# A decoder layer on one core: the second layer's expert results are added onto the residual rows in DRAM by the scatter

### What is the reference?

```python
x = x + attn(layernorm(x), qkv, o_proj, gamma, beta)        # x1
x = x + xattn(layernorm(x), itok, ctx, ctx, ctx)            # x2: one of 4 experts per token, by its id
x = x + ffn(layernorm(x), gate_w, w1, w2, w3)               # x3: the best 2 of 12 experts per token

# xattn: y = (silu(h @ ctx[e].T) * (h @ ctx[e].T)) @ ctx[e] for the token's expert e, 256 wide
```

### What does the change do?

The x1 rows are written to a DRAM tensor `x2_rows`, the scatters of the second layer add onto it (`compute_op=ALU.add`), and the rows read back are x2 itself. The spare rows at the end of that tensor, 14 x 128 of them, are cleared once from a tile of zeros. VectorE's sums are gone, and TensorE and the statistics wait for the read back itself. The scatters wait for the clear and for the x1 rows of their half. The third layer's scatters stay plain (`ALU.bypass`).

```diff
+            sp.wait_ge(s_warm, 3)
+            sp.dma_start(x2_dram[T:T + NT2 * P, :].rearrange("(j p) d -> p j d", p=P),
+                         zeros[:, :].rearrange("p (o d) -> p o d", o=1).to_broadcast([P, NT2, D])).then_inc(s_cleared, 16)
+
             h3_rows = h3_dram.rearrange("(c p) d -> p c d", p=P)
+            x2_rows = x2_dram[0:T, :].rearrange("(c p) d -> p c d", p=P)
             for b in range(B):
+                sp.wait_ge(s_x1, TB * (b + 1))
+                sp.dma_start(x2_rows[:, b * TB:(b + 1) * TB, :], x1_sb[:, b * TB:(b + 1) * TB, :]).then_inc(s_x1_out[b // BH], 16)
                 sp.wait_ge(s_norm[2], TB * (b + 1))
                 h2_rows = h2_dram[b // BH].rearrange("(c p) d -> p c d", p=P)
                 sp.dma_start(h2_rows[:, b % BH * TB:(b % BH + 1) * TB, :], h2_sb[:, b * TB:(b + 1) * TB, :]).then_inc(s_h2_out[b], 16)
 
-            y2_rows = y2_dram[0:T, :].rearrange("(c p) d -> p c d", p=P)
             for h in range(HALVES):
                 X2.scattered(sp, NT2H * (h + 1))
                 for t in range(h * NT // 2, (h + 1) * NT // 2):
-                    sp.dma_start(y2_sb[:, t, :], y2_rows[:, t, :]).then_inc(s_y2_in[t], 16)
+                    sp.dma_start(x2_sb[:, t, :], x2_rows[:, t, :]).then_inc(s_x2_in[t], 16)
...
                 def scatter(j):
                     pool.wait_ge(blk.s_y, j + 1)
+                    if blk is X2 and j == 0:
+                        pool.wait_ge(s_cleared, 16)
+                    if blk is X2 and j % NT2H == 0:
+                        pool.wait_ge(s_x1_out[j // NT2H], 16 * BH)
                     pool.indirect_dma_start(
                         out=blk.dst, in_=rows_out[:, j % 4, :], in_offset=None,
                         out_offset=bass.IndirectOffsetOnAxis(ap=blk.routing.dest[:, j:j + 1].bitcast(U32), axis=0),
+                        compute_op=ALU.add if blk is X2 else ALU.bypass,
                     ).then_inc(blk.s_done[j % 4], 16)
...
             dve.memset(mean_mat[:, :], 1.0 / D).then_inc(s_warm, 1)
+            dve.memset(zeros[:, :], 0.0).then_inc(s_warm, 1)
...
-            def second_residual(b):
+            def third_moments(b):
                 for t in range(b * TB, (b + 1) * TB):
-                    dve.wait_ge(s_y2_in[t], 16)
-                dve.tensor_tensor(x2_sb[:, b * TB:(b + 1) * TB, :], x1_sb[:, b * TB:(b + 1) * TB, :],
-                                  y2_sb[:, b * TB:(b + 1) * TB, :], ALU.add).then_inc(s_x2, TB)
-                dve.wait_ge(s_x2, TB * (b + 1))
+                    dve.wait_ge(s_x2_in[t], 16)
                 moments(3, x2_sb, b)
 
-            def late_sum(t):
-                dve.wait_ge(s_y2_in[t], 16)
-                dve.tensor_tensor(x2_sb[:, t, :], x1_sb[:, t, :], y2_sb[:, t, :], ALU.add).then_inc(s_x2, 1)
-
             def late_stats(t):
-                dve.wait_ge(s_x2, t + 1)
+                dve.wait_ge(s_x2_in[t], 16)
                 dve.bn_stats(stats[:, 3, t, :], x2_sb[:, t, :]).then_inc(s_stat[3], 1)
...
-                pe.wait_ge(s_x2, t + 1)
+                pe.wait_ge(s_x2_in[t], 16)
```

More of the change, by code:

```diff
@@ L62, in decoder_layer @@
         h2_dram = [nc.dram_tensor(f"h2_rows{h}", [T // HALVES, D], F32).ap() for h in range(HALVES)]
-        y2_dram = nc.dram_tensor("y2_rows", [T + NT2 * P, D], F32).ap()
+        x2_dram = nc.dram_tensor("x2_rows", [T + NT2 * P, D], F32).ap()
         h3_dram = nc.dram_tensor("h3_rows", [T, D], F32).ap()
@@ L80, in decoder_layer @@
         warm_bf = sb("warm_bf", [P, S], BF16)
+        zeros = sb("zeros", [P, D])
         qkv_sb = sb("qkv_sb", [P, 3, KD, D])
@@ L104, in decoder_layer @@
         x2_sb = x_sb
-        y2_sb = xh_sb
         y3_sb = sb("y3_sb", [P, TOPK, NT, D])
@@ L250, in decoder_layer @@
         s_h2_out = [sem(f"s_h2_out{b}") for b in range(B)]
-        s_y2_in = [sem(f"s_y2_in{t}") for t in range(NT)]
-        s_x2 = sem("s_x2")
+        s_x2_in = [sem(f"s_x2_in{t}") for t in range(NT)]
+        s_x1_out = [sem(f"s_x1_out{h}") for h in range(HALVES)]
+        s_cleared = sem("s_cleared")
         s_shift = sem("s_shift")
@@ L282, in __init__ @@
                 self.s_prod = sem(f"{tag}_prod")
-                self.s_high = sem(f"{tag}_high")
-                self.s_low = sem(f"{tag}_low")
                 self.s_prodT = sem(f"{tag}_prodT")
                 self.s_prodT_sb = sem(f"{tag}_prodT_sb")
-                self.s_rest_sb = sem(f"{tag}_rest_sb")
                 self.s_second = sem(f"{tag}_second")
@@ L294, in scattered @@
                     eng.wait_ge(self.s_done[m], 16 * len(range(m, tiles, 4)))
-        X2 = ExpertBlock("x2", R2, ctx_sb, D, D, [ctx_sb[:, k] for k in range(KD)], h2_dram, y2_dram)
+        X2 = ExpertBlock("x2", R2, ctx_sb, D, D, [ctx_sb[:, k] for k in range(KD)], h2_dram, x2_dram)
         X3 = ExpertBlock("x3", R3, w13_sb, 2 * F3, F3, [w2a_sb], [h3_dram], y3_dram)
+        X3.s_high, X3.s_low, X3.s_rest_sb = sem("x3_high"), sem("x3_low"), sem("x3_rest_sb")
         def pipeline(tiles, step):
@@ L844, in first_half @@
                 if 0 <= n < BH:
-                    second_residual(n)
+                    third_moments(n)
                 if BH <= n < 2 * BH:
@@ L867, in _ @@
             late = NT // 2
-            late_sum(late)
-            late_sum(late + 1)
             late_stats(late)
-            late_sum(late + 2)
             late_stats(late + 1)
             best_two(late)
-            late_sum(late + 3)
             late_variance(BH)
```

### Where does the old version spend its time?

How to read it: one execution, slowest core, us unless ns; L and a number is a source line. 1 busy time by engine, 2 the same in 40 slices (tenths; PEclk the granted TensorE clock), 3 DMA queues, 4 the chain that set the end, 5 groups by cost and what they waited for, 6 DMA issues and landing times.

```text
span 186.6 us, 3282 instructions
## 1 busy us (share of the span) xinstructions
PE 154.5 (83%) x880; PEld 121.4 (65%) x880; DVE 110.9 (59%) x436; ACT 69.2 (37%) x196; POOL 96.8 (52%) x117
## 2 busy tenths in 40 slices
PE   7899989976799999977699889999999988982000
PEld 5688868854688886866589557777776666661000
DVE  4555787877555667656895075665565554550264
ACT  0546736361466566523230014433433333332000
POOL 6422010165778776811143776877877778776000
PEclk9999999999999999999799999999999999999555
DMA  5899999214433337143110233323323323323595
GB/s 206 269 453 423 385 274 208 88 40 135 130 99 113 97 106 225 56 146 110 56 58 4 84 112 88 112 88 111 115 91 108 104 95 114 105 94 112 177 301 197
DMA packets 13008, 27.49 MB, mean 147 GB/s; under 512 B 2296, under 2 KB 9472, under 8 KB 12480
## 3 DMA queue, kind: packets, MB, share of 16 engines
q1 hardware_dynamic: 8320, 15.35, 24.7%
q0 software_dynamic: 3936, 10.75, 18.1%
q10 hardware_dynamic: 736, 1.19, 1.7%
HBM read 18.76 MB, written 8.52 MB: 146 GB/s over the span
## 4 chain that ended last, share of the span: by engine, by line
PE 49%; DMA 17%; POOL 12%; DVE 10%; issue 7%; SPq 2%; ACT 1%; DVEq 0%; POOLq 0%
PE bank L1045 32%; POOL y_rows L417 6%; POOL rows_in L410 5%; PE bank L1056 5%; DMA rows_in<-h_rows,r_src 4%; DMA y_rows<-rows_out,r_dest 4%; PE bank L1180 3%; DMA xh_sb<-y_rows 3%; DMA y_sb<-y_rows 3%; PE bank L1121 2%; PE bank L1191 2%; DMA x_sb<-in_x 1%; PE bank L1200 1%; PE bank L1082 1%; SPq L343 1%
## 5 line engine op out<-in xcount | busy, mean ns | idle before, releaser
L410 POOL DMA_INDIRECT rows_in<-h_rows,r_src x41 | 40.2, 981 | 18.3 <-issue 10.4
L417 POOL DMA_INDIRECT y_rows<-rows_out,r_dest x41 | 40.5, 987 | 14.4 <-issue 10.1
L1045 PE MATMUL bank<-w_sb,rowsT 128*128 x108 | 34.0, 437 | 0.8 <-DVE rowsT L719 0.6
L732 DVE TENSOR_TENSOR prod_sb<-silu_sb,bank 128x160 f32<-128x160 f32 (+1 forms) x41 | 14.6, 355 | 29.2 <-ACT silu_sb L1002 29.2
L1002 ACT ACTIVATE silu_sb<-bank 128x160 f32<-128x160 f32 (+1 forms) x41 | 13.5, 330 | 44.1 <-PE bank L1045 44.0
L1056 PE MATMUL bank<-warm_bf 128*128 128x256 bf16 x162 | 23.5, 303 | 1.2 <-DVE warm_bf L470 1.2
L1045 PEld LDWEIGHTS bank<-w_sb,rowsT 128*128 128x128 f32 x108 | 18.4, 190 | 5.6 <-issue 1.3
L1008 ACT ACTIVATE rows_out<-bank 128x256 f32<-128x256 f32 x41 | 15.7, 383 | 16.8 <-PE bank L1045 15.9
L1180 PE MATMUL bank<-ident,rows_in 128*128 128x128 f32 x82 | 16.4, 283 | 5.2 <-DMA rows_in<-h_rows,r_src 3.8
L715 DVE COPY rowsT<-bank 128x256 f32<-128x256 f32 x39 | 16.5, 422 | 7.1 <-PE bank L1180 6.6
L1056 PEld LDWEIGHTS bank<-warm_bf 128*128 128x128 bf16 x162 | 17.6, 110 | 4.6 <-DVE warm_bf L470 1.2
(11 more groups left out here) (159 smaller groups left out, 251.9 us busy)
## 6 DMA issues: line engine op xcount, KB each, us to landing
w_sb<-in_w_t SPq DMA_DIRECT2D x1, 3840.0 KB, 14.7
y_sb<-y_rows SPq DMA_DIRECT2D x8, 256.0 KB, 5.1
w2a_sb<-in_w_lo_t SPq DMA_DIRECT2D x1, 1536.0 KB, 21.8
y_sb<-in_w_hi_t SPq DMA_DIRECT2D x4, 384.0 KB, 21.9
ctx_sb<-in_ctx_t SPq DMA_DIRECT2D x1, 1024.0 KB, 6.0
h_rows<-xn_sb SPq DMA_DIRECT2D x4, 256.0 KB, 3.0
xh_sb<-y_rows SPq DMA_DIRECT2D x8, 128.0 KB, 3.2
h_rows<-h_sb SPq DMA_DIRECT2D x4, 256.0 KB, 3.0
```

Of the source, the lines that this page charges most:

```text
L410: pool.indirect_dma_start(out=rows_in[:, j % 4, :], out_offset=None, in_=blk.src[j * len(blk.src) // blk.tiles], in_offset=bass.IndirectOf ...
L417: pool.indirect_dma_start(out=blk.dst, in_=rows_out[:, j % 4, :], in_offset=None, out_offset=bass.IndirectOffsetOnAxis(ap=blk.routing.dest ...
L732: dve.tensor_tensor(prod_sb[:, m % 2, 0:blk.width], silu_sb[:, m % 2, 0:blk.width], bank[2 + m % 2][:, factor0:factor0 + blk.width], ALU.m ...
L1045: ins = pe.matmul(dst, a, c, start=(k == 0), stop=(k == len(lhs) - 1))
```

### How fast was the old version?

| what | before |
|---|---|
| time, median of 3 | 187.36 us |
| profiled execution: its time / its span | 188.34 us / 186.6 us |
| TensorE busy | 154.5 us (83%) |
| VectorE busy | 110.9 us (59%) |
| GpSimd busy | 96.8 us (52%) |
| chain that ended last: TensorE / DMA / GpSimd / VectorE | 49% / 17% / 12% / 10% |
| queue q1 (SyncE's and ScalarE's transfers): MB, share of 16 engines | 15.35 MB, 24.7% |
| queue q0 (gathers and scatters): MB, share | 10.75 MB, 18.1% |

### Did it help?

Slower: a run takes 7.5% more time than it did.

The changed kernel takes 202.62 us (median of 4, 201.05 to 205.75) where the one before takes 187.43 us (187.33 to 189.76). The ratio is 1.075, 95% interval 1.0631 to 1.0869: slower by 7.5%, and 11 us above the top of the predicted range.

The account below looks back on a forecast made before the run. The path was taken as the first gather's wait, TensorE's second-layer tiles and the round trip from last scatter to router. +1.5 (clear) + 2.0 (landing) - 1.8 (sums) = +1.7 us gave 189.0 us, range 186.6 to 191.5 us.

Parts of the forecast that it names:

- GpSimd's hold for an adding scatter: Second layer's scatters: GpSimd's issue time per scatter was taken as unchanged when the scatter adds, so no cost was counted.
- The clear ahead of the first gather: Before the second layer's first gather: clear and x1 copies queue ahead of the normalised rows' write, landing later; +1.5 us.
- The later landing of an adding scatter: End of each half's scatters: fetching the old row before writing adds 1 us likely, counted twice; +2 us.
- What goes away: Behind the second layer's scatters, up to the last router choice: VectorE's sums vanish, counted as 0.6 + 1.2 = -1.8 us.
- The sum: Whole kernel: +1.5 us, +2.0 us and -1.8 us give +1.7 us, 189.0 us; chance of slower 0.71.

### Why was the prediction wrong?

The measured 15.2 us have two causes. GpSimd is held 0.58 us longer by each of the 14 adding scatters, which the prediction set to zero, and it paces the second layer, so that the stretch from the first to the last scatter grew by 6.6 us. And the clear of the spare rows delayed the write that the first gather waits for, so that the layer's first scatter began 8.0 us later; the prediction had 1.5 us there. At the end of the layer the two are of about the same size. In whole kernels, with chips and runs that scatter by several us, the addition was the larger: without it the kernel took 193.3 us, without the clear 198.5 us, with both 202.6 us.

**GpSimd's hold for an adding scatter: the failed step.** The prediction took the issue time per scatter as unchanged. It went from 0.99 us to 1.57 us, 14 times. In the second layer GpSimd issues a gather and a scatter for each tile; a pair took 2.58 us before and 3.16 us after, while TensorE took 2.18 us for a tile before. GpSimd was the slower of the two already, so nearly all that was added went into the stage: between the beginnings of the first and the last scatter lie 13 holds, 13 x 0.58 = 7.5 us, and that time grew from 26.44 to 33.08 us, 6.6 us. From 81 us on GpSimd did hardly anything but scatters that were ready, one every 1.85 us. Made plain again (x1 then missing from the result), the scatters took 26.26 us for that stretch and the kernel 193.3 us instead of 202.6 us. Plain scatters with 0.73 us of filler work on GpSimd behind each took 34.14 us, so the longer hold is enough and the adding transfer itself is not needed to explain the stretch. The Trainium skill, DMA: Bandwidth & Descriptors, SWDGE vs HWDGE vs iDMA, says that for DMAs issued from GpSimd "a Q7 core runs C++ to compute the descriptor bytes"; that GpSimd's hold can depend on what kind of transfer is described fits this, and by the traces it is 0.58 us longer for the addition. What GpSimd does in the added 0.58 us was not measured.

**The clear ahead of the first gather: right mechanism, too small a term.** The prediction had the clear on the queue in front of the write that the first gather waits for, and gave it +1.5 us. The write landed 6.95 us later, at 44.82 us instead of 37.87 us, and the first scatter of the layer began 8.0 us later. Its rate for the clear alone, 1.8 MB in 4.4 us or 416 GB/s, was not far off: 374 to 385 GB/s came from 36 to 42 us. But the term did not follow from its own numbers. It had the clear end near 38 us and two copies of x1 at 0.6 us each behind it; with the write's own 2.15 us that gives a landing near 41.4 us, 3.5 us later and not 1.5. The rest is what the clear meets. The last weights were still moving at 34 us; the first pair's h2 rows, written at 30 us before, now queued behind the clear as well; and SyncE, which issues in order, sat 10.71 us in the issue of the first copy of x1. So five transfers, 2.9 MB, went out in a row from about 34 us on, and the clear itself landed at 42.1 us, not near 38. Without the clear, and with the copies of x1 in place, that issue took 0.39 us and the first gather began at 38.70 us. The Trainium skill, DMA: Bandwidth & Descriptors, Queues, rings and completion order, says that on each DMA engine descriptors are consumed in ring order; by that rule a write issued behind the clear is taken up on each engine behind the clear's part there, and the trace agrees: the clear landed at 42.1 us (13.3 + 28.8), the write behind it at 44.82 us.

A second effect came with it, and cost little. TensorE had nothing to do from 42 to 48 us, and its granted clock fell from 1.00 to 0.50, the lower of its two levels (1.2 GHz), for the first tiles. After the change (from:to us, length; busy; granted clock, DMA share, GB/s):

```profile
44.00:48.00 4.00, 0.00 (x0) 0.00 (x0) 0.00 (x0) 0.00 (x0) 1.98 (x2) 0.56 0.13 39
48.00:52.00 4.00, 2.74 (x8) 1.78 (x8) 1.75 (x5) 0.00 (x0) 2.88 (x4) 0.50 0.26 76
52.00:56.00 4.00, 2.81 (x9) 1.98 (x9) 2.29 (x9) 0.41 (x2) 2.49 (x3) 0.50 0.61 187
```

Before the change the clock is 1.00 in all of 44 to 56 us. The first four products of a tile took 1.91 us there after the change (at 50.43 us) and 1.03 us before (at 43.33 us).

But the first scatter did not come much later for it, as GpSimd's eight gathers pace this stretch too. From the first gather to the first scatter the changed kernel, run again, took 13.41 us with the clock at 0.50 from 44 to 52 us, and the kernel without the clear 13.65 us with the clock at 1.00; before the change it was 13.14 us. The 14.22 us of the changed kernel's first trace has two waits of GpSimd in it that are longer than the usual 0.30 us: 0.94 us for later normalised rows to land and 0.59 us for a result.

**The later landing of an adding scatter: right in size, counted once too often.** Predicted about 1 us more, twice; measured 3.72 us instead of 2.42 us for the last one, +1.3 us. Of the two halves only the last stands on the path of this trace: the first half's read back held the products of the last tile in the kernel before, but now GpSimd's row of scatters is later than that. In the changed kernel's second trace not even the last landing is on the path; there it goes from GpSimd's small operation for the norm to ten warm-up products of TensorE (2.14 us) and on to the transposes.

**What goes away: the size came, but not from the sums.** Predicted 1.8 us in all, 0.6 us for the first half's sum and 1.2 us for the second half's. From the landing of the last scatter to the finished router choice the changed kernel takes 6.88 us (96.74 to 103.62) and the kernel before 9.33 us (80.77 to 90.10), 2.45 us less. But 2.3 us of this lie before the rows are back in SBUF: the read back was in 2.05 us after the landing (96.74 to 98.79) instead of 4.36 us (80.77 to 85.13). Why is open. The read back's transfer on the path, 1.99 us here and 3.95 us before, took 1.87 and 2.07 us in two other kernels with adding scatters, and 3.58 and 4.08 us in the two kernels with plain scatters and no filler. Those have no sums either, so the missing sums are not the reason. That this term was near is luck. The first half's sum of 0.69 us brought nothing, as GpSimd set the pace there. With neither the clear nor the addition, when only the copies and the missing sums are left of the change, the kernel took 189.6 us beside 190.2 us, no difference within the noise; in that run the clock was at 0.50 from 88 to 96 us, in the router stage, and from the last scatter's beginning to the router choice it took 12.87 us where the kernel before took 11.75 us. Whether the missing sums bring anything that lasts is therefore open.

**The sum.** +6.95 us to the first gather, +1.1 us more to the first scatter (mainly GpSimd's two longer waits), +6.6 us for GpSimd's hold, +1.3 us for the landing, -2.45 us in the router stage, -0.8 us behind it: +12.7 us in the profiled runs (186.6 to 199.3 us), where the prediction had +1.7 us. The direction was right; the zero for the hold and the +1.5 us for the clear were wrong, and they make nearly all of the difference. Whole kernels agree with this: dropping both the clear and the addition takes the time from 202.6 to 189.6 us. Moving the clear behind that write, with all else kept, gave back only about 2 us (201.9 to 199.8 us, which is within the noise): the first gather began 3.8 us earlier, but its transfer took 4.88 us beside the clear and the first scatter began only 2.2 us earlier, so more than half of the cost stays with the bytes.

### What carries over to other kernels?

Letting an indirect scatter add saves VectorE cheap, mostly hidden work and pays with the issuing engine's time: before such a change, look at how long GpSimd is held per transfer and how many microseconds a tile leaves it; here 2.58 us a pair against TensorE's 2.18 us a tile left nothing. A one-time clear or fill is not free because nobody waits for it: ask what is issued behind it on the same queue, add up all transfers that then stand in a row, and ask whether the issuing engine itself gets stuck. A stall in front of TensorE can let its clock fall; whether that costs time depends on which engine sets the pace behind it. Here it was GpSimd, and little was lost. And a term taken as "unchanged" is an estimate too: the hold of an adding scatter had been measured nowhere before the change, so it deserved a range.

### What did the runs show of the hardware?

- An indirect scatter of 128 rows of 1 KB holds GpSimd for 0.99 us when plain and 1.57 us when it adds, in all four traces with adding scatters (1.574, 1.575, 1.591 and 1.578 us on average), and lands after a median of 2.4 to 2.5 us when plain and 3.8 to 3.9 us when it adds. How GpSimd's scatters landed in the second layer, first before, then after the change:

```profile
DMA to landing us min/median/max: 2.4/2.4/3.0
```

```profile
DMA to landing us min/median/max: 3.7/3.8/4.8
```

- One 256 KB transfer can hold SyncE for 10.71 us in its issue when 1.8 MB of 1 KB rows and the weights are still queued ahead (9.0 to 11.0 us in all four traces with the clear there, 0.39 us without the clear). Behind the clear alone, moved to where nearly all weights had landed, such an issue took 0.36 us (at 40.02 us, with the clear still moving). What exactly is full was not measured.
- With GpSimd one small operation between two indirect DMAs costs about its own length: 0.73 us of power operation lengthened a pair by 0.70 us (3.28 against 2.58 us).
